# Another form of the delta rule, the filters and the gate in a decoder layer

**Profiler page.** How to read it: one execution, slowest core, us unless ns; L and a number is a source line. 1 busy time by engine, 2 the same in 40 slices (tenths; PEclk the granted TensorE clock), 3 DMA queues, 4 the chain that set the end, 5 groups by cost and what they waited for, 6 DMA issues and landing times.

```text
span 215.3 us, 5219 instructions; the slowest of 8 cores (207.3 to 215.3 us)
## 1 busy us (share of the span) xinstructions
PE 195.3 (91%) x2348; PEld 149.7 (70%) x2348; DVE 91.6 (43%) x201; ACT 72.4 (34%) x142; POOL 60.9 (28%) x31
## 2 busy tenths in 40 slices
PE   7699993968898999999999999998788999999991
PEld 5258762856685869767978755687665459989991
DVE  0089988822589301000010744518731342314334
ACT  2053175018511214710100811474125155215340
POOL 4045959099997000000000020000006370700000
PEclk9799999679985555555575599999999999999999
DMA  5999999961800000000003989900000405000001
GB/s 129 248 309 334 236 193 254 350 223 34 364 0 0 3 0 3 3 0 3 0 3 12 328 142 363 310 26 0 0 3 0 136 12 149 0 0 3 0 0 49
DMA packets 8835, 22.73 MB, mean 106 GB/s; under 512 B 1421, under 2 KB 6606, under 8 KB 8014
## 3 DMA queue, kind: packets, MB, share of 16 engines
q1 hardware_dynamic: 7998, 21.62, 34.4%
q10 hardware_dynamic: 816, 0.79, 1.4%
HBM read 22.14 MB, written 0.26 MB: 104 GB/s over the span
## 4 chain that ended last, share of the span: by engine, by line
PE 70%; DVE 16%; issue 5%; DMA 3%; ACT 3%; SPq 0%; DVEq 0%; ACTq 0%
PE psum L816 9%; PE psum L1196 5%; PE psum L1174 5%; PE psum L1237 5%; PE psum L692 5%; PE psum L798 4%; PE psum L919 4%; PE psum L848 4%; PE psum L917 4%; PE psum L1002 4%; DMA arena<-in_xT_dram 3%; DVE arena L1275 3%; PE psum L1245 2%; PE psum L947 2%; DVE psum L1340 2%
## 5 line engine op out<-in xcount | busy, mean ns | idle before, releaser
L392 POOL TENSOR_TENSOR arena<-arena 128x2048 f32<-128x2048 f32 (+2 forms) x15 | 41.2, 2749 | 12.8 <-DMA arena<-in_gW_dram 11.8
L692 PE MATMUL psum<-arena 128*128 128x256 f32 x90 | 27.3, 445 | 1.2 <-DVE arena L1251 1.2
L692 PEld LDWEIGHTS psum<-arena 128*128 128x128 f32 x90 | 19.5, 227 | 5.4 <-DVE arena L1251 1.2
L816 PE MATMUL psum<-arena 80*32 80x24 f32 x512 | 20.6, 246 | 0.0
L816 PEld LDWEIGHTS psum<-arena 80*32 80x32 f32 x512 | 19.7, 179 | 1.2 <-issue 0.5
L408 POOL TENSOR_SCALAR arena<-arena 128x512 f32<-128x512 f32 x1 | 1.6, 1565 | 54.6 <-DMA arena<-in_Wo_dram 54.6
L413 POOL TENSOR_SCALAR arena<-arena 128x1536 f32<-128x1536 int32 x3 | 12.3, 4084 | 11.2 <-DMA arena<-in_wdT_dram 6.6
L434 ACT ACT_TABLE_LOAD x11 | 14.1, 1283 | 2.4 <-issue 2.3
L479 ACT ACTIVATE arena<-psum 80x512 f32<-80x512 f32 x16 | 9.2, 593 | 16.4 <-PE psum L798 16.4
L798 PE MATMUL psum<-arena 128*80 128x128 f32 x64 | 12.5, 341 | 2.3 <-ACT arena L479 1.8
L703 PE MATMUL psum<-arena 128*128 128x512 f32 (+1 forms) x24 | 11.3, 608 | 2.1 <-DMA arena<-in_Wk_dram 1.9
(11 more groups left out here) (197 smaller groups left out, 311.7 us busy)
## 6 DMA issues: line engine op xcount, KB each, us to landing
arena<-in_gW_dram SPq DMA_DIRECT2D x5, 2048.0 KB, 14.9
arena<-in_taps_dram SPq DMA_DIRECT2D x2, 960.0 KB, 28.4
arena<-in_ctxT_dram SPq DMA_DIRECT2D x1, 1601.0 KB, 15.9
arena<-in_ctx_dram SPq DMA_DIRECT2D x1, 1536.0 KB
arena<-in_wgT_dram SPq DMA_DIRECT2D x1, 768.0 KB, 12.4
arena<-in_wuT_dram SPq DMA_DIRECT2D x1, 768.0 KB, 4.5
arena<-in_wdT_dram SPq DMA_DIRECT2D x1, 768.0 KB, 6.5
arena<-in_xT_dram SPq DMA_DIRECT2D x2, 256.0 KB, 6.3
```

Source lines behind the costliest of these rows:

```text
L392: pool.tensor_tensor(y, x, sl(w1_raw, 0, P, r0 + n * HF, (1, n * HF)), ALU.add).then_inc(w1_add, 1)
L692: pe.matmul(bank(into, 0, P, 0, (1, 2 * P)), warm[:, 0:P], warm, start=True, stop=True, skip_group_check=True)
L816: last = pe.matmul(bank(UNIT_BANK[f], BLK * h, BLK, j * FB * NF, (1, FB * NF)), sl(win, 0, WIN, c, (D, BLK)), sl(taps, 0, WIN, c * FB * NF ...
```

**Starting point.**

- time, median of 3 runs: 216.97 us (215.97 to 217.24)
- the profiled execution's own time: 217.07 us
- its span, slowest of 8 cores: 215.3 us
- TensorE busy: 195.3 us (91%), 2348 matmuls
- VectorE busy: 91.6 us (43%)
- ScalarE busy: 72.4 us (34%)
- GpSimd busy: 60.9 us (28%)
- TensorE share of the chain that ended last: 70%

**Task.**

```python
q = silu(dwconv(hs @ Wq, conv_q)); k = silu(dwconv(hs @ Wk, conv_k)); v = silu(dwconv(hs @ Wv, conv_v))
T = inv(eye - attn); u = T @ v; w = T @ kb
def step(S, inp):
    q_i, k_i, u0, w_i = inp
    local = where(incl, q_i @ sw(k_i), 0.0)
    u_i = u0 - w_i @ S
    o_i = q_i @ S + local @ u_i
    return (S + sw(k_i) @ u_i, o_i)
S, o = scan(step, S0, (qs, ks, us, ws))
paths = stack([dwconv(v, fir_s), dwconv(v, fir_m), dwconv(v, fir_l), o, v])   # lengths 3, 15, 64
stats = concatenate([mean, mean of squares, mean of |x|, norm of each path])
logits = gelu(concatenate([hs, stats]) @ gW1 + gb1) @ gW2 + gb2
probs = softmax(logits / tau) * (1 - sum(eps)) + eps
o = einsum('blhp,blhpd->blhd', probs, paths)
x = layernorm(x + (o * rsqrt(mean(o * o) + 1e-05) * norm_w) @ Wo)
```

**Patch.** The recurrence is written as S(n+1) = (I - k'w) S(n) + k'u. The matrices I - k'w and the terms k'u of all steps are made ahead of the scan; the terms lie in PSUM and a step adds one product to them, after which ScalarE copies the state. u and w come from one product of 128 columns per tile and head. The query is convolved by diagonal matrices on TensorE and normalised before use; q - w'local is made once. A filter group is eight matmuls of 96 columns over all heads; the outputs are copied to token order by DMA. Three filter groups stand behind the products of the second level (one behind each of the second level's products and the joins), and five from the u and w products on. The gate and the mixture work in token order, and the mixture, the output projection and the queries go tile by tile. GpSimd's sums are cut into adds of 512 columns.

```diff
-                for j in range(FCH):
-                    for h in (2 * ct, 2 * ct + 1):
-                        c = h * DV + g * FCH + j
-                        last = pe.matmul(bank(UNIT_BANK[f], BLK * h, BLK, j * FB * NF, (1, FB * NF)),
-                                         sl(win, 0, WIN, c, (D, BLK)), sl(taps, 0, WIN, c * FB * NF, (1, FB * NF)),
+                    for i in range(FCH):
+                        d = f * FCH + i
+                        last = pe.matmul(bank(2 * (f % 2), 0, P, i * SLOT, (1, H * FB * NF)),
+                                         sl(win, 0, WIN, d, (DV, H * BLK)), sl(taps, 0, WIN, d * FB * NF, (DV * FB * NF, H), (1, FB * NF)),
                                          start=True, stop=True, skip_group_check=True)
...
-                for h in range(H):
-                    ct, p0 = by_head_pair(h)
-                    inverse = sl(u_all, 0, P, (t * H + h) * P, (1, P))
-                    pe.matmul(bank(6, 0, P, h * DV, (1, DV)), inverse, sl(vb, 0, P, t * D + h * DV, (1, DV)),
-                              start=True, stop=True, skip_group_check=True)
-                    last = pe.matmul(bank(7, p0, DV, ct * P, (1, P)), sl(kb, 0, P, t * D + h * DV, (1, DV)), inverse,
-                                     start=True, stop=True, skip_group_check=True)
+                for h in range(H):
+                    last = pe.matmul(bank(4 + t, 0, P, h * 2 * DV, (1, 2 * DV)), sl(u_all, 0, P, (t * H + h) * P, (1, P)),
+                                     sl(vk, 0, P, uw_of(t, h, 0), (1, 2 * DV)), start=True, stop=True, skip_group_check=True)
+                last.then_inc(uw_mm, 1)
+            filters(1)
...
+            def next_state(n):
+                pe.wait_ge(state_ready, n)
+                i, at = state_bank(n)
                 for h in range(H):
                     ct, p0 = by_head_pair(h)
+                    last = pe.matmul(bank(i, p0, DV, at + ct * DV, (1, DV)), sl(m_t, p0, DV, ((n - 1) * CT + ct) * DV, (1, DV)),
+                                     sl(state(n), p0, DV, ct * DV, (1, DV)), start=False, stop=True, skip_group_check=True)
+                last.then_inc(chain_mm, 1)
...
+            pe.wait_ge(trans_ready, 2)
+            next_state(1)
+            for n in (4, 6, 5, 7):
+                last = queries_less(n)
+            last.then_inc(q_less_mm, 1)
+            filters(1)
+            next_state(2)
+            filters(1)
+            next_state(3)
...
+            filters(1)
+            next_state(4)
+            sum_statistics(4)
+            next_state(5)
+            outputs_state(4)
+            outputs_state(5)
+            next_state(6)
+            outputs_state(6)
+            sum_statistics(2)
+            outputs_state(7)
+            sum_statistics(4)
+            hidden_tokens(HM * CT)
...
+            scale_paths(0)
+            add_paths(0)
+            sum_squares(0)
+            normalise(0)
```

More of the change, by code:

```diff
@@ L57 @@
 WORDS = 53200
-FILL = {"first keys": 4, "squares": (2, 2), "last values": 2, "joined halves": 2, "scan": {3: 3, 4: 1, 5: 3}, "statistics": 4,
-        "turned statistics": 1, "mixture": 10, "turned mixture": 2, "x1": 2, "turned x1": 1, "queries": 1}
+FCH = 8
+FGROUPS = DV // FCH
+SLOT = P
+FILL = {"first keys": 4, "squares": (2, 2), "last values": 2, "statistics": 4, "turned statistics": 1, "mixture": 8, "x1": 2}
 def sl(buf, p0, n, off, *dims):
@@ L116, in build, with path @@
         bqk = new(CT)
-        state = new(2 * CT * DV)
+        states = new((STEPS - 1) * CT * DV)
         bv_rep, w1_s = new(CT * P), new(HF)
         w1_part, w2_sb = new(NPATH * HF), new(HM * H * NPATH)
-        fir = new(NF * FB * DV)
-        v_blk = new(FB * DV)
+        PT, PH = H * NPATH * DV, NPATH * DV
+        paths = new(TQ * PT)
         xT = new(CT * W)
+        def path(t, first, count):
+            tiles = range(TQ) if t is None else (t,)
+            return sl(paths, 0, P, tiles[0] * PT + first * DV, (PH, len(tiles) * H), (DV, count), (1, DV))
         A = top[0]
         y_k, y_v, qT, y_q, q_raw = new(CT * W), new(CT * W), new(CT * Q), new(CT * Q), new(CT * (Q + CONV_K))
[L127 to L132, removed]
+        kT, vT, k_tok, vk = new(CT * W), new(CT * W), new(CT * W), new(2 * CT * W)
+        sq_fir, sq_o, sq_v = y_k, vk[:, 0:512], vk[:, 512:1024]
+        sq_fir = sl(y_k, 0, P, 0, (1, TQ * H * NF * DV))
+        mix, sq_mix = kT[:, 0:512], kT[:, 512:1024]
+        onT, statsT = vT[:, 0:CT * Q], vT[:, CT * Q:CT * Q + Q]
         PW = len(KV) * P
@@ L296, in load_w1, with fir_half, state, state_bank @@
                             dr(a["gW1"], (D + p * ROWS * P) * HF, (ROWS * HF, P), (1, ROWS * HF))).then_inc(w1_in[p], 16)
[L299 to L306, removed]
+        def fir_half(f, first):
+            return [(bank(2 * (f % 2), BLK * h, BLK, h * FB * NF, (1, FB), (FB, NF), (SLOT, FCH)),
+                     sl(fir, BLK * h, BLK, f * FCH, (NF * DV, FB), (DV, NF), (1, FCH))) for h in range(first, first + 2)]
+        def state(n):
+            return states[:, (n - 1) * CT * DV:n * CT * DV]
+        def state_bank(n):
+            return 6 + n % G, n // G * CT * DV
+        def trans_at(n):
+            return 4 + n % G, (n - 1) // 2 * CT * DV
+        def uw_of(t, h, w):
+            return t * H * 2 * DV + h * 2 * DV + w * DV
+        ON_BANK, WO_BANK, X1T_BANK, QK_BANK = (0, 4), (1, 5), (2, 6), (3, 7)
         FFN_BANK = (0, 1, 2, 4, 5, 6, 0, 1, 2, 3, 4, 5)
@@ new lines, in _ @@
+            sum_w1(0)
+            sum_w1(1)
+            pool.wait_ge(s_step, 3)
+            for i in range(TW // 2):
+                pool.wait_ge(k_kept, i + 1)
+                pool.tensor_tensor(sl(vk, 0, P, uw_of(2 * i, 0, 1), (2 * DV, 2 * H), (1, DV)),
+                                   sl(k_tok, 0, P, 2 * i * D, (DV, 2 * H), (1, DV)),
+                                   sl(s2neg, 0, P, 2 * i * H, (1, 2 * H), (0, DV)), ALU.mult).then_inc(kb_ready, 1)
+            for p in range(2, NPATH):
@@ L485, in _ @@
                 act.activation(k_tok[:, i * 2 * D:(i + 1) * 2 * D], bank(4 + i, 0, P, 0, (1, 2 * D)), ACT.Copy).then_inc(k_kept, 1)
+            keep_win(0)
+            keep_win(1)
+            act.wait_ge(v_conv_mm, 1)
+            act.activation(conv_dst(3), bank(PROJ_BANK[3], 0, P, 0, (1, W)), ACT.Silu).then_inc(silu_done, 1)
+            keep_win(2)
+            keep_win(3)
+            act.wait_ge(q_conv_mm, 1)
+            act.activation(qT, bank(5, 0, P, 0, (1, CT * Q)), ACT.Silu).then_inc(q_silu, 1)
+            act.wait_ge(q_silu, 1)
+            act.activation(y_q, qT, ACT.Square).then_inc(q_squared, 1)
+            for w in range(4, 8):
+                keep_win(w)
             load_table(ACT.Sqrt)
@@ new lines, in _, with keep_state @@
+            keep_uw(0)
+            keep_uw(2)
+            keep_fir(3)
+            def keep_state(n):
+                act.wait_ge(chain_mm, n)
+                i, at = state_bank(n - 1)
+                act.activation(state(n), bank(i, 0, P, at, (1, CT * DV)), ACT.Copy).then_inc(state_ready, 1)
+            keep_state(1)
+            keep_fir(4)
+            for n in range(2, STEPS):
+                keep_state(n)
+                if n <= 4:
+                    keep_fir(n + 3)
+                if n == 2:
+                    act.activation(sq_v, path(None, VALUE, 1), ACT.Square).then_inc(sq_ready, 1)
+                    load_table(ACT.Sqrt)
@@ new lines, in _ @@
+            act.wait_ge(fir_sent, 16 * TQ * H)
+            act.activation(sq_fir, path(None, 0, NF), ACT.Square).then_inc(sq_ready, 1)
+            act.wait_ge(o_mm, OWN_STEPS)
+            act.activation(sl(paths, 0, P, DELTA * DV, (PT, TQ), (2 * PH, CT), (1, DV)), bank(4, 0, P, 256, (CT * DV, TQ), (DV, CT), (1, DV)),
+                           ACT.Copy).then_inc(o_act, 1)
+            act.wait_ge(o_dve, 1)
+            act.wait_ge(o_act, 1)
+            act.activation(sq_o, path(None, DELTA, 1), ACT.Square).then_inc(sq_ready, 1)
@@ L867, in _ @@
-            pe.wait_ge(k_kept, 2)
+                    ct, b = divmod(w, NWIN // CT)
+                    if w == 0:
+                        pe.wait_ge(q_kept, 2)
+                    if w >= 2:
+                        pe.wait_ge(win_kept, w - 1)
+                    if b == 0:
+                        pe.wait_ge(silu_done, 3 + ct)
+                    for i in range(WPB):
+                        first = OWN + FB * (b * WPB + i + 1) - WIN
+                        last = pe.transpose(bank(w % 2, 0, WIN, i * P, (1, P)), sl(vT, 0, P, ct * W + first, (1, WIN)), ident)
@@ new lines, in windows, with filters @@
+                    last.then_inc(win_mm, 1)
+                done_win[0] += count
+            done_fir = [0]
+            def filters(count):
+                for f in range(done_fir[0], done_fir[0] + count):
+                    if f == 0:
+                        pe.wait_ge(win_kept, NWIN)
+                        pe.wait_ge(taps_in, 16 * CT)
+                    if f == 1:
```

(180 more changed lines are left out.)

791 lines of the change are left out of this document (278 added, 513 removed).

**Forecast.** From 57 us on the kernel before was taken as bound by TensorE at 0.50 clock. 217 minus 41, 11, 9 and 2 is 154; with 8 us for low clock and GpSimd waits, 162 us, between 151 and 176.

**Outcome.** The edit saved 5.3% of the run time.

The changed kernel is faster by 5.3%: its ratio to the kernel before is 0.947 (95% interval 0.935 to 0.959). The median of its executions is 209.98 us against 217.11 us, but in some of them part of the cores ran longer at a lower clock, and the ratio leaves these out. The profiled execution took 204.71 us with a span of 202.9 us, and another one 206.53 us. The forecast was 162. The profiled execution of the kernel before took 217.07 us, at that kernel's median.

A forecast was written before the change was run, and what follows sets the result against it.

The forecast's parts named there:

- From the first product of u and w to the last filter group: Stretch from 57.1 to 115.6 us, read as nothing but matmuls at half clock: 17 us estimated for its 58.5.
- the price of the filters: 64 filter matmuls of 96 columns at 0.18 us: 8 to 12 us, five of the eight groups inside the stretch.
- The chain of states: Scan that only multiplies a state by a precomputed matrix: seven steps of 1.2 to 1.7 us.
- The 16 products of u and w: In the stretch from 57 us, 16 products instead of 64: 3 us.
- a partly low clock: Allowance of 8 us for a clock that stays low in part, and for waits on GpSimd's weight sums.
- To the first u and w product: Ahead of 57 us, 2 us were taken off.
- From the last filter group to the turned statistics: From 115.6 to 139.0 us, regrouping matmuls go; copies by DMA, filter sums and delta path's sums leave 12 of 23 us.
- From there to the first scores: From the statistics to the scores at 166.0 us, the mixture works tile by tile: 18 of 27 us.
- The end: Cross-attention and feed-forward, 49 us, with nothing taken off in the sum.
- The forecast of the other side: TensorE keeps 0.50 clock through cross-attention and feed-forward (49 us nears 90), new chain at half clock: 219 us; slower, chance 0.02.

**Why the prediction was wrong.**

The direction was right, and so was the place of the main saving, but not its mechanism. From the first product of u and w to the last filter group 58.6 us became 32.2, where 17 had been forecast. On the chain that ended last, 11.6 of these 26 us are the products of u and w (17.3 to 5.7 us), 13 are the scan and what else stood between (21.2 to 8.1 us), and under 2 are the filters: 20.1 us for all eight groups before, 18.4 for five, while the other three now stand ahead of the stretch with 11.1 us.

The step that failed is the price of the filters. The change makes a filter group of eight matmuls over all heads, 64 in all. The prediction put them at 0.18 us each, from products at full clock in the kernel before, so at 8 to 12 us. They took 30.2 us, 3.4 to 3.7 us a group. The chain of states, put at seven steps of 1.2 to 1.7 us inside the stretch, was not what failed: all that is neither filters nor products of u and w took 8.1 us there, with three of the steps in it and the others behind the last group.

**The main cause of the small gain is that the new filter groups are no cheaper than the old ones: they hold twice the passes (recorded matmuls) that were priced, and each pass takes 0.23 us, for two reasons of which either alone holds a group at 3.4 to 3.7 us. The weights are read with 256 bytes between columns, and the granted clock stands at 0.50 for five of the eight groups.** With the columns side by side a group took 1.8 to 2.0 us at granted clock 1.00 but still 3.7 us at 0.50, and the kernel 201.95 us. With side-by-side columns and twelve fill matmuls ahead, which brought the clock to 1.00, seven groups took 1.8 to 2.0 us, all eight 17.4 instead of 30.2, and the kernel 196.68 us; the changed kernel had taken 204.7 us in its profiled execution. With seven of eight filter matmuls left out it took 187.36 us, so some 18 us of filter time stood on the path to the end. That is the largest share of the miss of 43 us, and not all of it: even that kernel is 25 us above the forecast. The rest lies in the other stretches, below.

- The count. The rows that gave 0.18 us show two passes in 0.36 us, and these two are one matmul as written. The 0.18 us are thus the price of a pass, but 8 to 12 us come out of them only with the 64 matmuls written, where the trace holds 128 passes. At that price 128 passes are 23.0 us, more than the 20.5 of the old filters: the rows at hand promised no saving there. The 16 products of u and w, put at 3 us, are 32 passes and took 5.7 us, 0.18 us a pass. Side by side at granted clock 1.00 a pass takes 0.11 to 0.12 us, so that all eight groups would still be 14 to 16 us, an estimate from 1.76 to 1.97 us a group.
- The read. At clock 1.00 a group took 3.4 to 3.7 us with the step of 256 bytes and 1.8 to 2.0 us without it. The Trainium skill (SBUF — State Buffer, Door 1: The DMA port swizzle) says that accesses within a line of 16 bytes run at full rate and that each crossing to a new line costs; the traces agree with that, 3.4 to 3.7 against 1.8 to 2.0 us. The Trainium skill (TensorE: Matmul & The Clock Gate, LDWEIGHTS) puts a load of 128 columns at 128/1.2, or 107 ns, so that an estimate by that page is 1.7 us for 16 loads; the trace agrees for contiguous columns at full clock, 1.76 us.
- The clock. It stood at 0.50 while TensorE was busy all the time: in the changed kernel from about 54 to 70 us, behind a strided group and 64 small products, and from about 81 to 98 us, behind two strided groups and small products. It rose to 1.00 in between, late in the u and w products. The forecast had allowed 8 us for a partly low clock but had used a full-clock price for the groups. The prediction read the stretch of the kernel before as matmuls alone at 0.50; the clock was 1.00 in its first 5 us, and 0.6 us on the chain are a copy of ScalarE. The old groups had nothing to win from the clock: they took 2.5 us at 1.00 as at 0.50.
- To the first u and w product, 2 us had been taken off; it came 9 us later. Three groups of 3.7 us stand there. They are not all of it: with the filters nearly out it still came at 62.0 instead of 57.0 us, behind ScalarE's table loads and copies.
- From the last filter group to the turned statistics, 12 us were forecast and 20.4 measured. A copy took 3.3 us, as the 3 forecast, but the copies landed 10 us behind the group, as eight issues take 6 us one after another; the issues had been put at nothing. With half of them on a second queue and gW1's load ahead, 2 us of the stretch went; the three sums of 1.75 us, the delta path's sums and 1.7 us of fill are the rest.
- From there to the first scores, 18 us were forecast, 26.2 measured. The first mixture tile was ready 12.5 us in, and then took another 13.7 us to the scores. In TensorE's order the second tile's turning and output projection stand ahead of the first tile's scores, and in VectorE's a 2.27 us sum of the second tile ahead of the first tile's scaling. With the clock held at 1.00 there by fill, this stretch was no shorter. That the order is the cause is read from the traces and not shown; another order wasn't run.
- The end, taken as unchanged at 49 us, took 58.0. Some 4 us of it lie between the first scores and the sums of context (17.2 us, 12.8 before), where the clock began at 0.50 and the second tile came later. With the clock held at 1.00 by fill they took 15.1 us, so about 2 of the 4 us are the clock's; that the second tile made the rest is not shown. Another 4 lie behind a scaling of VectorE that took 3.62 us instead of 0.41 beside a conversion of GpSimd of 4.08 us; before, that conversion had fallen elsewhere. It happened on all eight cores. Where the conversion came later, the scaling took 0.41 us: on every core with the conversions cut into pieces, with an end of 52.5 us, and on one core of the run with side-by-side columns and fill, with whole conversions and an end of 52.2 us.

The forecast of the other side, a half clock through cross-attention and feed-forward, did not come: the clock was at 1.00 in most of it.

**What to carry to other kernels.**

Fewer matmuls are not cheaper matmuls: count the passes that the record will hold, and price a full-array pass by the load of its weights, at the step with which they are read, and at the clock that the stretch will have. Two limits can give the same duration, so removing one shows little; look for the duration at either clock before naming a cause. When a stage is shortened, check what then meets in time: queued DMA issues, another tile's work ahead in an engine's order, a long instruction of GpSimd beside VectorE.

**What the runs showed of the hardware.**

- Sixteen weight loads of 80 x 128 elements with their matmuls took 1.8 to 2.0 us with the columns side by side at granted clock 1.00, 3.4 to 3.7 us with 256 bytes between them at 1.00, and 3.6 to 3.7 us at 0.50 either way.
- A filter matmul, written once on 4-byte floats, stands in the record as two, each with a weight load of its own: 64 written are 128 there.
- Twelve added fill matmuls, 7.07 us on the chain, made the kernel 5 us faster (201.95 to 196.68 us), as the clock held 1.00 over the next 20 us.
- The granted clock stood at 0.50 in stretches in which TensorE was busy for 10.00 of 10.00 us, as from 90 to 100 us of the kernel before.
- Copies of 80 x 512 elements by ScalarE took 0.59 us with 64 elements side by side and 1.07 us with 512 bytes between the elements written.
- VectorE's scaling of 128 x 256 elements took 2.8 to 4.3 us on the eight cores of the changed kernel beside GpSimd's conversion and 0.41 us apart from it.
